# Four-layer graph network: edge groups of 126 x 8 in place of 128 x 8

## The edit

P, the number of partitions that a group of edges takes, goes from 128 to 126. A group then holds 1008 edges, and the number of groups is rounded up to a multiple of four, 200. All tiles of edges and all transfers of them are laid out by P and G. The transposed one-hot keeps its 128 x 1024 elements, of which the last 16 columns are set to zero once.

```diff
-P, S = 128, 8
+P, S = 126, 8
 GE = P * S
-G = -(-E // GE)
+G = -(-E // (GE * 4)) * 4
 EP = G * GE
 Q = 4
 IT = G // Q
...
             ch(vec.memset(trip_flat, 0.0))
+            ch(vec.memset(oht[:, GE:S * W], 0.0))
             dve.sem_inc(s_zero, 1)
...
-                        vec.tensor_scalar(oht[:, :], drow[:, q % 2, :], node_col[:, bass.ds(w, 1)], None,
+                        vec.tensor_scalar(oht[:, 0:GE], drow[:, q % 2, :], node_col[:, bass.ds(w, 1)], None,
                                           ALU.is_equal).then_inc(s_oh[3][0], 1)
```

## What the kernel has to compute

```python
edge_index = jnp.stack([src, dst])
x = _layernorm(x + _L0_gnn_ref(x, edge_index, edge_weight, ...))   # segment_sum(x[src] * edge_weight, dst) / weights, normed
x = _layernorm(x + _L1_gnn_ref(x, edge_index, edge_attr_64, ...))  # segment_sum(relu(x[src] + edge_attr), dst), two layers
x = _layernorm(x + _L2_gnn_ref(x, edge_index, ...))                # segment_sum(concat(x[dst], x[src] - x[dst]) @ W.T + b), batch norm
x = _layernorm(x + _L3_gnn_ref(x, edge_index, edge_type_8, ...))   # attention over 8 relations

# in _L3_gnn_ref, for each relation r
h = x @ Wr
e = leaky_relu((h @ a_src)[src] + (h @ a_dst)[dst])
m = segment_max(e, dst)
w = where(mask, exp(e - m[dst]), 0)
alpha = w / segment_sum(w, dst)[dst]
out = out + segment_sum(alpha[:, None] * h[src], dst) + br
```

## The kernel as it stood

| what | value |
|---|---|
| time, median of 3 | 12558.45 us |
| the profiled execution's own time | 12529.69 us |
| its span | 12527.9 us |
| GpSimd busy | 6491.7 us (52%) |
| TensorE busy | 3627.6 us (29%) |
| VectorE busy | 3233.7 us (26%) |
| ScalarE busy | 329.6 us (3%) |
| indirect DMAs | 6272 |
| mean HBM traffic | 41 GB/s |

### One profiled run, no edit

The page is one execution under the profiler, slowest core; times in us unless marked ns, Lnnn a source line. Parts: engine busy times, 40 slices in busy tenths (PEclk is TensorE's granted clock), DMA queues, the critical chain, the costliest instruction groups (busy, mean ns, idle before and its releaser), DMA issues.

```text
span 12527.9 us, 99249 instructions
## 1 busy us (share of the span) xinstructions
PE 3627.6 (29%) x17244; PEld 2972.1 (24%) x17245; DVE 3233.7 (26%) x5805; ACT 329.6 (3%) x648; POOL 6491.7 (52%) x6716
## 2 busy tenths in 40 slices
PE   2222222242222222332222222560000000003558
PEld 2222222242222222222222222230000000002555
DVE  2111111141111111221111111322222222286554
ACT  0000000010000000000000000110000000000000
POOL 6666666525656655446666666025666555302443
PEclk6555555555555555555555555555555555557885
DMA  1000000011111111111111111132222222302220
GB/s 41 20 21 21 21 21 21 20 37 40 42 41 42 42 39 41 36 28 22 22 22 22 22 22 23 47 112 65 70 69 67 66 67 66 61 0 49 72 71 19
DMA packets 620736, 509.88 MB, mean 41 GB/s; under 512 B 405721, under 2 KB 405721, under 8 KB 620574
## 3 DMA queue, kind: packets, MB, share of 16 engines
q0 software_dynamic: 200704, 212.34, 8.0%
q1 hardware_dynamic: 391778, 239.40, 7.2%
q10 hardware_dynamic: 28224, 57.82, 1.2%
HBM read 405.06 MB, written 103.99 MB: 41 GB/s over the span
## 4 chain that ended last, share of the span: by engine, by line
another core or an unknown queue 33%; issue 21%; DVE 16%; DVEq 15%; PE 13%; ACT 1%; DMA 1%; POOL 0%; ACTq 0%; SPq 0%; POOLq 0%; PEldq 0%
PE p_sum L679 6%; DVEq L213 5%; DVE oh L931 3%; DVEq L931 2%; DVE oh L945 2%; PE p_a L777 1%; DVEq L209 1%; DVEq L926 1%; DVEq L1193 1%; DVE sel L1196 1%; DVE sel L1200 1%; DVEq L1189 1%; PE p_sum L834 1%; DVE msg L1005 1%
## 5 line engine op out<-in xcount | busy, mean ns | idle before, releaser
L486 POOL DMA_INDIRECT gat<-x_d,idx x3136 | 3035.7, 968 | 2259.4 <-DMA idx<-in_src_p 1314.4
L679 PE MATMUL p_sum<-oh,msg 128*66 128x128 f32 (+1 forms) x6272 | 1410.0, 417 | 3679.7 <-DVE oh L931 1706.0
L486 POOL DMA_INDIRECT gat<-rel_d,idx x1568 | 1491.8, 951 | 1560.4 <-DMA idx<-key_d 1046.5
L679 PEld LDWEIGHTS p_sum<-oh,msg 128*66 128x66 f32 (+1 forms) x6272 | 1269.4, 227 | 3819.9 <-DVE oh L931 3062.9
L486 POOL DMA_INDIRECT gat<-in_x,idx x1568 | 1532.6, 977 | 986.7 <-DMA idx<-in_src_p 498.3
L937 DVE TENSOR_TENSOR sum_t<-sum_t,p_sum 64x128 f32 (+1 forms) x588 | 164.9, 280 | 5263.6 <-remote 4255.5
L679 PE MATMUL p_sum<-oh,gat 128*64 128x128 f32 x3136 | 687.5, 410 | 1741.2 <-DVE oh L931 1302.6
L679 PEld LDWEIGHTS p_sum<-oh,gat 128*64 128x64 f32 x3136 | 615.3, 219 | 1813.4 <-DVE oh L931 1342.9
L931 DVE SCALAR_TENSOR_TENSOR oh<-dstf,fine_col,iota 128x512 f32<-128x512 f32 x1176 | 833.5, 748 | 470.5 <-issue 359.6
L793 PE MATMUL p_sum<-trip_s,oht 128*128 x2344 | 201.8, 237 | 2352.8 <-DVE oht L1193 1454.0
L793 PEld LDWEIGHTS p_sum<-trip_s,oht 128*128 128x128 bf16 x2344 | 168.7, 166 | 2387.4 <-issue 2387.4
(11 more groups left out here) (240 smaller groups left out, 3057.9 us busy)
## 6 DMA issues: line engine op xcount, KB each, us to landing
he_d<-gat ACTq DMA_DIRECT2D x196, 288.0 KB
gat<-he_d SPq DMA_DIRECT2D x196, 288.0 KB, 2.7
ea<-in_edge_attr SPq DMA_DIRECT2D x196, 256.0 KB
gat<-x_d,idx POOLq DMA_INDIRECT x3136
drow<-dst_d SPq DMA_DIRECT2D x196, 256.0 KB
rel_d<-sum_t SPq DMA_DIRECT2D x14, 2016.0 KB, 6.4
gat<-in_x,idx POOLq DMA_INDIRECT x1568
gat<-rel_d,idx POOLq DMA_INDIRECT x1568
```

What stands on the lines that cost most here:

```text
L486: nc.gpsimd.indirect_dma_start(out=gat[:, q, s, 0:width], out_offset=None, in_=table, in_offset=bass.IndirectOffsetOnAxis(ap=idx[:, q, s:s ...
L679: ins = nc.tensor.matmul(p_sum[0:width, 0, 0:W], lhs(q, s), oh[:, 0, s, :], start=(s == 0), stop=(s == S - 1))
```

## A guess before measuring

Four gather passes, paced by GpSimd's gather issue and standing still, fill most of the run. Passes +204, last edge pass +17 and scans +10 make +231 us on 12558: 12789, say 12785 us, range 12450 to 12930.

## Timing with the edit

Slower: a run takes 0.94% more time than it did.

The changed kernel takes 12681.67 us (median of 10 runs, 12663.52 to 12709.07), the kernel before 12557.41 us (median of 10 runs): ratio 1.0094, 95% interval 1.008 to 1.0108. It is slower by 0.9%, some 124 us, where 230 us had been forecast. The profiled executions span 12662.2 and 12527.9 us.

A forecast was written before the change was run, and what follows sets the result against it.

The forecast's parts named there:

- Four more groups cost 2% of each gather pass, 204 us: Gather passes 0 to 3: all grow by 4/196 for four added groups, 10013 x 0.0204 = 204 us.
- 1.25 us is a price per instruction: GpSimd's gathers: issue stays 1.25 us each although rows go from 128 to 126; 1600 gathers a pass replace 1568.
- The standing still is a price per group: GpSimd waiting for new indices, about 450 to 590 us a pass, goes by groups because slots are freed group by group.
- Pass 4 and the scans add 27 us: Behind the gather passes: last edge pass, 832 us, grows 17 us; scans, 504 us, grow 10 us over 1600 columns.
- All four passes grow alike: Gather passes of 2518, 2550, 2410 and 2535 us: each grows by the same 4/196.
- The other way that was named: Gathers over 14 DMA engines: 0.94 us becomes about 0.82, giving about 12020 us; chance of faster by over 0.5%: 0.22.

## Review

### Why the prediction was right in direction and nearly twice too large

In this part "passes" are the four gather passes, 0 to 3, and "standing still" is the time of a pass in which GpSimd issues no gather, beyond the usual distance from one gather's start to the next (the pitch).

**The main cause of the measured outcome.** The kernel became 124 us slower (ratio 1.0094) as the net of two effects of opposite sign, each measured alone. Four more groups with gathers of 128 rows: ratio 1.0167, 190 us more by the medians. Gathers of 126 rows in 196 groups, which leaves out two rows of each: ratio 0.9892, 127 us less. The product is 1.0057; the whole change measured 1.0094 (1.008 to 1.0108). What is left, 0.4%, is about the uncertainty of the three ratios together; the spans of the profiled executions say +231 and -71 us, together 160, where the whole change has 134. The prediction had the first effect and nothing of the second. That the direction came out as forecast hangs on the first effect being the larger of the two, which the prediction never weighed; in that it was lucky.

**"Four more groups cost 2% of each gather pass, 204 us."** Right. With 200 groups of 128 rows and nothing else the passes grew by 66, 67, 43 and 58 us, 234 together.

**"1.25 us is a price per instruction."** This step failed. In the changed kernel a gather takes 0.997 us in place of 0.945 and the pitch is 1.302 us, so the issue of a pass grew by 123 us (1960 to 2083) and not by 40. Two rows fewer made the instruction dearer. The packet records of the DMA queue show how the rows are laid out: at 128 rows each gather moves 16 packets of 8 rows; at 126 it moves 14 packets of 9 rows and two fillers of 36 bytes, and 16 completion packets in both cases. That agrees with the Trainium skill, "DMA: Bandwidth & Descriptors", in the section on why a DMA increments its semaphore by 16: the number of engines is the largest up to 16 that divides the slowest dimension of both sides, here the 126 rows. A gather of 112 rows moves 16 packets of 7 rows and took 933 ns. So a row less in each of 16 packets is worth 12 ns, while going to 14 packets of nine rows costs 52; whether the ninth row or the fillers cost that was not separated.

**"The standing still is a price per group."** This step failed too, and it has the larger share. GpSimd's standing still fell from 550, 560 and 435 us to 414, 410 and 313 in passes 0 to 2, with more groups. It is the end of a chain: while GpSimd streams gathers, the semaphore that tells VectorE's add of the end of TensorE's products rises late, by over 1 us in some 60% of the groups and by up to 30 us in the kernel before; no slot comes free, and GpSimd fills those that it has and stops. In the groups where it had stopped, the add went some 4 us after the last gather. So the pass is not paced by the price of a gather plus a fixed rest. In passes 0 to 2 a dearer gather is paid in the stream and more than given back in the pauses (with 126 rows and 196 groups 85 us more of issue in each, and 172, 156 and 118 us less standing still), and a cheaper one earns nothing: gathers of 112 rows saved 19 us of issue in each pass and lengthened the standing still by 7 to 88 us, ratio 1.0015.

That the time is given back through this delay was tested by taking most of the delay away. With one element written by GpSimd behind each gather, and a wait for it, the late part of VectorE's adds (the time from the end of the products to the add, less the usual 0.25 us) fell from 1001, 1121 and 1173 us in passes 0 to 2 to 143, 627 and 35, GpSimd's pauses (gathers that start more than 3 us apart) from 254 to 8 in the four passes, and the kernel before became 7.5% faster (12579.99 to 11636.74 us). In that form the change cost 5.8%, and in passes 0 to 2 the standing still no longer shrank (222 us in pass 2 with the change, 225 without). The price of the rows is not the same there: the pitch grew by 95 ns and not by 52. So the 5.8% is not what the change would cost in the kernel before without the giving back; that nothing is given back is what the run shows.

**"Pass 4 and the scans add 27 us."** The stretch behind the last gather grew by 20 us. The scans stayed at 504 us, pass 4 grew from 832 to 844.

**"All four passes grow alike."** They did not: -13.5, -26.4, +0.5 and +155.3 us. In pass 3 the dearer gather is paid in full: with gathers of 126 rows and 196 groups it grew by 132 us (85 of issue, 47 of standing still) while the others shrank by 34 to 88 us. The stores and loads that also went to 126 rows are not needed for that. The delay behind TensorE's products is there in pass 3 too, and it got smaller: 461 us before, 286 in the changed kernel. What grew is VectorE's idle time ahead of the one-hot of the destinations, which needs its row of destinations from SyncE: 565 us before, 733 in the changed kernel, 727 with 126 rows and 196 groups. Why pass 3 gives nothing back where passes 0 to 2 do is open.

**The other way that was named** (126 rows over 14 engines make a gather cheaper, 0.82 us, 12020 us) had the spread right and its sign wrong.

**What stays open** is the mechanism of the delay itself. The runs show when it occurs (while GpSimd issues gathers back to back), what it delays (the semaphore increment behind TensorE's products, and not VectorE's start once it has come) and what takes most of it away (a write of one element by GpSimd and a wait for it behind each gather: 3295 us of late part in passes 0 to 2 became 805; behind every eighth gather alone, 2925). A pitch of 1.30 us without them left 3133. They don't show which unit is held: since the ends of products are modelled, the products themselves may have ended late, or only the increment. Nor do they show whether the write, the wait or the moment between two gathers helps.

### What to carry to other kernels

Before a stall is priced per unit of work, find what ends it, and ask whether that end moves with the thing that is changed: here a dearer instruction shortened the stall behind it. Where a wait's releaser is unknown and takes a third of the chain, as here, it is worth a run of its own before anything smaller is tuned: the run that took most of it away was worth 7.5%, the change under study 0.9%. The price of one instruction doesn't settle the time either: a gather of 126 rows was dearer than one of 128, and the kernel with nothing else changed was 1.1% faster.

### What the runs showed of the hardware that had not been expected

- A gather of 126 rows (64 values each) takes 997 ns, of 128 rows 945 ns, of 112 rows 933 ns, at the median.
- In this kernel a stream of indirect DMAs on GpSimd, each straight behind the last, goes with a late handover from TensorE to VectorE: by up to 30 us, in all 1001 to 1173 us in each of three passes of 2400 to 2500 us. Of the 16 groups whose products ended while GpSimd stood still none was late. A write of one element and a wait for it behind each gather take three quarters of it away (3295 to 805 us) and bring the kernel from 12579.99 to 11636.74 us. This is slower per gather (pitch 1.303 in place of 1.250 us) and 7.5% faster in all.
- The Trainium skill, "SBUF — State Buffer", in its box on VectorE blocking DMA, tells of the other direction, VectorE in a fast mode starving GpSimd's descriptor work. In these traces GpSimd is not starved: its gathers keep to 945 ns at the median while VectorE is the one that waits.
